# Two attention layers over sorted edges: from two passes over the edges to one, with a running maximum

## The chip, the cores and the metric

The kernel runs on one core of a Trainium2 chip. The metric is the device time of one execution in microseconds (us). The times given for the kernel before are the median of three runs and the profile of one execution.

## The reference, cut to what matters

Four graph layers run one after another on 3,125 nodes with 128 features and 100,000 edges that are sorted by their target node `dst`. The first two (a sum over relations, and an edge MLP with a GRU in two rounds) are not touched. The third and the fourth are attention layers: per edge and head a score, a softmax over all edges with the same target, and a sum of the source's features with those weights.

```python
# layer 3 (4 heads of 32 features; a loop edge per node is appended to src and dst)
e = leaky_relu(a_s[src] + a_d[dst], 0.2)
m = segment_max(e, dst, num_segments=n)
e = exp(e - m[dst])
denom = segment_sum(e, dst, num_segments=n)
alpha = e / (denom[dst] + 1e-16)
agg = segment_sum(xw[src] * alpha[:, :, None], dst, num_segments=n)
# layer 4 (4 heads, each sums all 128 features; no loop edges; a GRU behind it)
e = leaky_relu(s_src[src] + s_dst[dst], 0.2)
ex = exp(e - segment_max(e, dst)[dst])
h_prime = segment_sum(ex / denom[dst] * Wh[src], dst)
```

Layer 3 is called the narrow one below (it sums 128 columns and 4 denominators per node), layer 4 the wide one (512 columns and the denominators; W, the features' matrix, is applied after the sum).

## The kernel before

The nodes are 25 blocks of 128. The sorted edges are padded so that a unit of 256 edges (two tiles of 128) has its targets in one block: 416 units, in 104 groups of 4 units (`UNITS`, `GROUPS`, `GU`; `GT` = 8 tiles per group). `bmap` says which block a unit belongs to; an engine that needs it loads the numbers of a group into registers (`unit_blocks`, L136). One-hot matrices (edge by target) and their transposes lie in DRAM as bf16 from an earlier layer.

Each attention layer has three stages, and a stage ends for all engines before the next begins.

- `stage_edge_max` (L1666): GpSimd issues one indirect DMA per tile, which gathers 128 rows of `t_both` (16 score parts and 128 features) by `src` (L625). ScalarE copies the score parts (L1724) and the scores (L1725), TensorE turns the parts (L1734), VectorE makes from them the matrix `spread` (L1764) and from `dst` the mask `away` (L644). Two matmuls of 512 columns per tile (L1750, L1751) put score or minus 1e30 for each target, head and edge into `vb`, which has four banks, two units' worth. VectorE reduces a unit to a maximum per target and head (`tmax`, L1787) and merges it into the block's maximum `mx` (L1772). SyncE meanwhile stores the gathered features of a group to `edge_rows` in DRAM (L1708).
- `stage_shift` (L1811): a few small VectorE operations make the shift of each node from the maximum, split it in three bf16 parts, and start the sums `acc` (from the loop edges in the narrow layer, from zeros in the wide one).
- `stage_attend` (L1859): SyncE loads `edge_rows` again, and the one-hots. TensorE fetches the shifts to the edges by eight small matmuls (`values`, L2016), VectorE makes the exponents (L2058 to L2066), ScalarE the weights (L1974). The products weight times features (`wr`) are made by VectorE in the narrow layer (L2101) and by VectorE for two heads (L2097) and ScalarE for two (L1997) in the wide one, where GpSimd splits the weights in three bf16 parts (L1950 to L1956) for the denominators. TensorE sums the products by target (`pa`, L2045 narrow, L2041 wide; `pd`, L2042), and VectorE adds each unit to its block's sums (L2077, L2076).

All engines work in the order in which their code is written, and wait for each other by semaphores; there is no scheduler. Loops run over two groups (`over_bodies`) or four; GpSimd's code is unrolled. At the functions below the line numbers are those of the profile.

## Time and profile before

| what | value |
|---|---|
| median of 3 runs | 8178.37 us (8173.46 to 8179.08) |
| the profiled execution: its own time | 8162.92 us |
| its span, first to last instruction | 8161.1 us |
| mean granted TensorE clock over the span | 0.791 of full speed |
| narrow layer, first gather to last addition into `acc` | 4571.70 to 6063.55 us |
| wide layer, the same | 6108.01 to 8026 us |

Times in the trace count from the start of the span. "Busy" leaves out waiting, register work and the issue of DMAs by a queue; an instruction's duration covers its whole way through the engine, so two that follow at once overlap by some 0.09 us on VectorE and ScalarE, and what a series costs is read from start to start. The granted clock is TensorE's, in shares of 2.4 GHz.

### The profile page before, as it was taken

To read this page: it belongs to the slowest core of one execution; us is meant where nothing else is said; L and a number is where in the kernel's file an instruction comes from. 1 tells how busy PE (TensorE), PEld (TensorE's weight loads), DVE (VectorE), ACT (ScalarE), POOL (GpSimd) and SP (SyncE) were. 2 spreads that over 40 slices of the span, in tenths; PEclk is the share of its full clock that TensorE was granted. 3 is DMA by queue.
4 is the path that set the end of the run, shared out by engine and by line. 5 is a ranking of instruction groups with operands and counts; after the bars stand their busy time and mean duration, and the time that the engine had idled before them with its cause. 6 is when DMAs were issued, how large, how long until landed. Compare 5 with 4: busy or idle time off the path is not lost. (4 is left out here: it accounts for less than half of the span.)

```text
span 8161.1 us, 123639 instructions
## 1 busy us (share of the span) xinstructions
PE 5168.5 (63%) x25786; PEld 3224.4 (40%) x25891; DVE 4759.8 (58%) x10601; ACT 2011.3 (25%) x4737; POOL 4841.5 (59%) x5473
## 2 busy tenths in 40 slices
PE   2000045555588888788887556666765665589998
PEld 1000034454466666566665211213651211134444
DVE  6333333343555555655555666667876666678885
ACT  1000034444322222222222100001320000057773
POOL 5777777777477776377775577774017777711110
PEclk9555556666699999899999666667987677789999
DMA  6111134444366565366663344445754444444441
GB/s 227 41 32 31 32 112 145 148 145 147 116 180 179 178 181 161 103 178 181 178 180 116 81 110 112 110 110 157 262 191 113 110 110 110 113 126 131 132 133 38
DMA packets 685741, 1069.31 MB, mean 131 GB/s; under 512 B 121474, under 2 KB 394406, under 8 KB 684614
## 3 DMA queue, kind: packets, MB, share of 16 engines
q1 hardware_dynamic: 496838, 636.70, 25.0%
q0 software_dynamic: 184768, 416.45, 19.3%
q10 hardware_dynamic: 4032, 15.08, 0.5%
q14 instruction: 74, 0.61, 0.0%
q8 instruction: 29, 0.48, 0.0%
HBM read 813.45 MB, written 254.30 MB: 131 GB/s over the span
## 5 line engine op out<-in xcount | busy, mean ns | idle before, releaser
L625 POOL DMA_INDIRECT rows<-t_mlp,src x1664 | 1573.4, 946 | 723.9 <-issue 383.3
L625 POOL DMA_INDIRECT rows<-t_both,src x1664 | 1588.4, 955 | 513.2 <-issue 506.5
L1787 DVE TENSOR_REDUCE tmax<-vb 128x4 f32<-128x1024 f32 x832 | 1016.7, 1223 | 681.0 <-PE vb L1751 517.3
L1750 PE MATMUL vb<-masked,away 128*128 128x512 bf16 x1662 | 906.5, 545 | 456.8 <-DVE spread L1764 441.8
L993 DVE TENSOR_TENSOR hs<-pp,rows 128x512 f32<-128x512 f32 x832 | 574.7, 691 | 970.5 <-DMA rows<-t_mlp,src 909.3
L517 POOL DMA_INDIRECT sorted_records<-rec,idx x782 | 760.3, 972 | 306.3 <-issue 238.2
L625 POOL DMA_INDIRECT rows<-t_rel,hw x832 | 785.2, 944 | 260.2 <-issue 230.7
L926 ACT ACTIVATE h<-hs 128x512 f32<-128x512 f32 x832 | 524.9, 631 | 1567.0 <-DVE hs L993 1389.9
L937 PE MATMUL pa<-h,oh 128*128 128x257 f32 x3328 | 884.2, 389 | 4.1 <-ACT h L926 4.1
L957 PE MATMUL pp<-wp,at 117*128 117x256 bf16 x3328 | 653.5, 278 | 360.5 <-DVE hs L993 339.6
L1751 PE MATMUL vb<-spread,tile 128*128 128x512 bf16 x1562 | 852.1, 546 | 3.3 <-DVE spread L1764 3.3
L959 PE MATMUL pp<-pdst,oht 128*128 x4992 | 837.6, 276 | 0.0
L2041 PE MATMUL pa<-wr,oh 128*128 128x512 f32 x1664 | 823.5, 636 | 0.1
L795 PE MATMUL pa<-wr,oh 128*128 128x128 f32 x1664 | 452.8, 420 | 434.4 <-ACT wr L754 427.9
L771 PE MATMUL pr<-ident,rbuf 128*96 128x128 bf16 x832 | 110.2, 314 | 871.3 <-DMA rbuf<-sorted_records 871.3
L937 PEld LDWEIGHTS pa<-h,oh 128*128 128x128 f32 x3328 | 582.6, 195 | 65.5 <-ACT h L926 5.7
L1724 ACT COPY score_parts<-rows 128x128 f32<-128x128 f32 x208 | 61.9, 298 | 2030.7 <-DMA rows<-t_both,src 2030.7
L1750 PEld LDWEIGHTS vb<-masked,away 128*128 128x128 bf16 x1664 | 204.3, 123 | 902.7 <-DVE tmax L1787 646.4
L795 PEld LDWEIGHTS pa<-wr,oh 128*128 128x128 f32 x1664 | 352.0, 295 | 505.1 <-ACT wr L754 275.7
L957 PEld LDWEIGHTS pp<-wp,at 117*128 117x128 bf16 x3328 | 305.8, 99 | 576.4 <-DVE hs L993 438.3
L959 PEld LDWEIGHTS pp<-pdst,oht 128*128 128x128 bf16 x4992 | 490.6, 98 | 77.9 <-issue 0.2
L1997 ACT ACTIVATE wr<-rows,w 128x128 f32<-128x128 f32 x1664 | 506.9, 387 | 2.6 <-PE pd L2042 1.8
(296 smaller groups left out, 7302.8 us busy)
## 6 DMA issues: line engine op xcount, KB each, us to landing
oht<-turned_onehots SPq DMA_DIRECT2D x416, 256.0 KB, 3.4
edge_rows<-rows SPq DMA_DIRECT2D x208, 512.0 KB, 3.8
rows<-edge_rows SPq DMA_DIRECT2D x208, 512.0 KB, 3.6
at<-attr_t SPq DMA_DIRECT2D x416, 156.0 KB
oh<-onehots SPq DMA_DIRECT2D x208, 256.0 KB, 3.5
at<-attr_t SPq DMA_DIRECT2D x416, 78.0 KB
onehots<-oh SPq DMA_DIRECT2D x104, 256.0 KB, 2.1
turned_onehots<-oht SPq DMA_DIRECT2D x104, 256.0 KB, 2.1
```

The source lines that it names most:

```text
L517: pool.indirect_dma_start(out=k["records"], out_offset=bass.IndirectOffsetOnAxis(ap=idx[:, q, j:j + 1], axis=0), in_=rec[:, q, j, :], in_o ...
L625: pool.indirect_dma_start(out=self.rows[:, slot // GU, 2 * (slot % GU) + t, :], out_offset=None, in_=self.table, in_offset=bass.IndirectOf ...
L795: mm = pe.matmul(o, oh[:, q, 2 * v + t, :], wr[:, q, 2 * v + t, :], start=t == 0, stop=t == 1)
L926: act.activation(h1[:, v % 2, :, 0:MH], hs[:, v % 2], ACT.Relu).then_inc(s_relu.sem, 1)
L937: mm = pe.matmul(pa[w % 2][:, 0:MH + 1], oh[:, w // GU, 2 * (w % GU) + t, :], h1[:, w % 2, t, :], start=t == 0, stop=t == 1)
L957: pe.matmul(o, at[:, q, c, j * P:(j + 1) * P], wp[:, c, :], start=c == 0, stop=False)
L959: mm = pe.matmul(o, oht[:, q, j, :], pdst[:, bass.ds(blocks[v], 1), c, :].rearrange("p a f -> p (a f)"), start=False, stop=c == PARTS - 1)
L993: dve.tensor_tensor(hs[:, v % 2].rearrange("p t f -> p (t f)"), pp[v % 2][:], ga.rows[:, q, 2 * v:2 * v + 2, :].rearrange("p t f -> p (t f)"),
L1750: pe.matmul(o, away[:, q, j, :], a["masked"][:].rearrange("p h e -> p (h e)"), start=True, stop=False)
L1751: mm = pe.matmul(o, a["tile"][:, j, :], spread[:, q].rearrange("p h e -> p (h e)"), start=False, stop=True)
L1787: dve.tensor_reduce(tmax[:, v, :], vb[:, 2 * (v % 2):2 * (v % 2) + 2, :].rearrange("p t (h e) -> p h t e", h=HEADS), AX.XY, ALU.max).then_ ...
L2041: pe.matmul(pa[v % NPA][:, 0:W], oh[:, q, j, :], wr[:, v, t, :], start=t == 0, stop=t == 1)
```

## The change

The three stages of each attention layer become one loop over the groups, `stage_edge_attention`, and in the narrow layer a short `stage_self` for the loop edges. In step g of the loop the engines work on three groups at once: the maxima of group g, the shifts and exponents of g-1, and the products and sums of g-2.

- The maximum is a running one. After group g-1 has been merged, `snapshot` takes for each of its four units the maximum its block has by then, makes the shift of it and splits it. In `rescale` the sums of the block that goes on from group g-3 into g-2 are multiplied once by exp(old shift minus new shift); the factor is a further 4 columns of the exponents.
- The features come from the gather's own ring of buffers (`rows`), which has 8 groups in the narrow layer and 4 in the wide one instead of 2. `edge_rows` is neither stored nor loaded, and ScalarE no longer copies the scores.
- The mask is made from the loaded bf16 one-hot as 1 minus it (`no_own`), with no need of `dst`. `spread` is made by ScalarE, in four operations of 128 columns. All products are ScalarE's: eight operations a unit, of 32 columns in the narrow layer and 128 in the wide one.
- TensorE does the masks' matmuls and the sums in turn. Its eight PSUM banks are now `vb` two (one unit instead of two), `tb` one, `em` one, `pa` two and `pd` two.
- In the wide layer GpSimd splits the weights of group g-4 before the gathers of group g.
- VectorE loads twelve block numbers a step. The loop bodies are longer, eight groups in the narrow layer and four in the wide one: VectorE's goes from 56 (maximum), 85 and 101 (attend, narrow and wide) instructions to 655 (narrow) and 365 (wide), ScalarE's from at most 154 to 458 and 268.

```diff
+def stage_edge_attention(p, k, a, sdm, sd, mx, table, acc, wide, skip=None, loads=()):
...
+    RING = 4 if wide else 8
+    LOOP = RING
...
+        vb = ctx.enter_context(nc.psum_tensor(unique("vb"), [P, 2, 512], F32))
+        tb, em = bank(ctx, nc, "tb"), bank(ctx, nc, "em")
+        pa = [bank(ctx, nc, f"pa{q}") for q in range(2)]
...
+                for u in range(UNITS):
+                    g, v = divmod(u, GU)
+                    if wide and v == 0 and g >= RING:
+                        split(g - RING)
+                    if g >= RING:
+                        pool.wait_ge(s_ra.sem, s_ra.at(u - GU * RING + 1))
...
+                    for h in range(HEADS):
+                        ins = act.activation(spread[:, r % 2, h, :], tb[:, 0:P], ACT.Copy, scale=a["head"][:, h:h + 1])
+                    ins.then_inc(s_spread.sem, 1)
...
+                    act.activation(scale[:, q], z[:, q, GT * HEADS:(GT + 1) * HEADS], ACT.Exp)
...
+                def products(g, r, v, first):
...
+                    for t in range(2):
+                        j = 2 * v + t
+                        for h in range(HEADS):
+                            to = wr[:, v, t, h * C:(h + 1) * C] if wide else wr[:, q, j, h * C:(h + 1) * C]
+                            what = rows[:, ring, j, SC:SC + D] if wide else rows[:, ring, j, SC + h * C:SC + (h + 1) * C]
+                            ins = act.activation(to, what, ACT.Copy, scale=w[:, q, j, h:h + 1])
+                    ins.then_inc(s_ra.sem, 1)
...
+                def step(g, r, i, before, after):
+                    for v in range(GU):
+                        if before >= 2 and v < GU - 1:
+                            products(g - 2, r - 2, v + 1, before == 2)
+                        if v == 1 and before >= 1 and after >= -1:
+                            onehots(g - 1, r - 1, i, before <= 2)
+                        if v == 2 and after >= 1:
+                            copy_scores(g + 1, r + 1, i, before < 1)
+                        if v == 3:
+                            if before >= 1 and after >= -1:
+                                weights(g - 1, r - 1, before <= 2)
+                            if after >= 1:
+                                spreads(g + 1, r + 1, before < 1)
+                            if before >= 1 and after >= -1:
+                                products(g - 1, r - 1, 0, before == 1)
...
+                def step(g, r, i, before, after):
+                    q = r % 2
+                    for v in range(GU):
+                        u = 4 * g + v
+                        if after >= 0:
+                            if v == 0:
+                                pe.wait_ge(s_away.sem, s_away.at(g + 1))
+                                pe.wait_ge(s_spread.sem, s_spread.at(g + 1))
+                            if not (before == 0 and v == 0):
+                                pe.wait_ge(s_red.sem, s_red.at(u))
+                            for t in range(2):
+                                o, j = vb[:, t, :], 2 * v + t
+                                pe.matmul(o, away[:, q, j, :], a["masked"][:].rearrange("p h e -> p (h e)"), start=True, stop=False)
+                                mm = pe.matmul(o, a["tile"][:, j, :], spread[:, q].rearrange("p h e -> p (h e)"), start=False, stop=True)
+                            mm.then_inc(s_bank.sem, 1)
+                        if v == 1 and before >= 1 and after >= -1:
+                            values(g - 1, r - 1, i, before == 1)
+                        if v == 3 and after >= 1:
+                            turn(g + 1, r + 1, False)
+                        if before >= 2:
+                            agg(g - 2, r - 2, i, v, before == 2)
...
+                def no_own(g, r, i, first):
...
+                    dve.tensor_scalar(away[:, r % 2].rearrange("p t n -> p (t n)"), oh16[:, place].rearrange("p t n -> p (t n)"),
+                                      -1.0, 1.0, ALU.mult, ALU.add).then_inc(s_away.sem, 1)
...
+                def snapshot(g, r, blocks):
...
+                    dve.wait_ge(s_max.sem, s_max.at(4 * g + 4))
+                    for v in range(GU):
+                        ins = dve.tensor_copy(cur[:, q, v].rearrange("p a h -> p (a h)"),
+                                              sdm[:, bass.ds(blocks[v], 1), :, :].rearrange("p b a h -> p (b a h)"))
+                    chain(ins, 1)
+                    chain(dve.tensor_tensor(sums[:], cur[:, q, :, 0, :], cur[:, q, :, 1, :], ALU.add), 2)
+                    chain(dve.scalar_tensor_tensor(out=cur[:, q, :, 1, :], in0=sums[:], scalar=SLOPE, in1=sums[:], op0=ALU.mult, op1=ALU.max), 3)
+                    whole = cur[:, q].rearrange("p v a h -> p v (a h)")
+                    chain(dve.tensor_copy(adm[:, q, :, 0, :], whole), 4)
+                    chain(dve.tensor_tensor(rest[:], whole, adm[:, q, :, 0, :], ALU.subtract), 5)
+                    chain(dve.tensor_copy(adm[:, q, :, 1, :], rest[:]), 6)
+                    chain(dve.tensor_tensor(rest[:], rest[:], adm[:, q, :, 1, :], ALU.subtract), 7)
+                    dve.tensor_copy(adm[:, q, :, 2, :], rest[:]).then_inc(s_adm.sem, 1)
...
+                        dve.tensor_tensor(z[:, q, GT * HEADS:(GT + 1) * HEADS], cur[:, 1 - q, GU - 1, 1, :], cur[:, q, 0, 1, :], ALU.subtract)
...
+                    dve.tensor_scalar(z[:, q], z[:, q], 0.0, None, ALU.min).then_inc(s_z.sem, 1)
...
+                def rescale(g, r, b):
+                    dve.wait_ge(s_w.sem, s_w.at(g + 1))
...
+                    dve.tensor_tensor(sums_, sums_, f.unsqueeze(2).to_broadcast([P, HEADS, C]), ALU.mult).then_inc(s_rs.sem, 1)
...
+                def step(g, r, i, before, after):
+                    back, own = min(before, 2), after >= 0
+                    count = GU * (back + own) if after >= -1 else GU
+                    blocks = blocks_at(4 * (g - back), count)
+                    for v in range(GU):
+                        u = 4 * g + v
+                        if own:
+                            dve.wait_ge(s_bank.sem, s_bank.at(u + 1))
+                            dve.tensor_reduce(tmax[:, v, :], vb[:].rearrange("p t (h e) -> p h t e", h=HEADS), AX.XY, ALU.max).then_inc(s_red.sem, 1)
+                        if v == 0 and before >= 1 and after >= -1:
+                            merge(u - 1, GU - 1, blocks[GU * back - 1], False)
+                            snapshot(g - 1, r - 1, blocks[GU * (back - 1):GU * back])
+                        if v >= 1 and own:
+                            merge(u - 1, v - 1, blocks[GU * back + v - 1], before == 0 and v == 1)
+                        if v == 0 and before > 2:
+                            rescale(g - 2, r - 2, blocks[0])
+                        if v == 1 and after >= 1:
+                            no_own(g + 1, r + 1, i, before < 1)
+                        if v == 2 and before >= 1 and after >= -1:
+                            exponents(g - 1, r - 1, i, before == 1)
+                        if before >= 2:
+                            add(g - 2, v, blocks[v], before == 2)
...
-                stage_edge_max(p, k, k["a"], es, k["mx2"], d["t_both"], d["edge_rows"], Skip(p, c3, k, skip, xw))
-            stage_shift(p, k, sc[:, 1], k["mx2"], adm, sc[:, 0], xw, acc)
-            stage_attend(p, k, es, adm, acc, d["edge_rows"], False)
+                stage_edge_attention(p, k, k["a"], sdm, sc[:, 1], k["mx2"], d["t_both"], acc, False, Skip(p, c3, k, skip, xw))
+            stage_self(p, sdm, sc[:, 0], xw, acc)
```

What stands where in an engine's program, at three places. First VectorE in the narrow layer, before: a piece of one group of the maximum stage (`mx_1` is the block's maximum; an ISA row computes an address).

```order
L1787 TENSOR_REDUCE tmax<-vb 128x4
L644 TENSOR_TENSOR away<-nodes,meta 128x1024
L1772 ISA
L1772 TENSOR_TENSOR mx_1<-mx_1,tmax 128x4
L1787 TENSOR_REDUCE tmax<-vb 128x4
L1772 ISA
L1772 TENSOR_TENSOR mx_1<-mx_1,tmax 128x4
L1787 TENSOR_REDUCE tmax<-vb 128x4
L1764 TENSOR_TENSOR spread<-tb_1,head 128x512
```

The same engine and layer, of the change: what stands between the first two reductions of a step, from the end of the four copies of `snapshot` to the next reduction (`cur` and `adm` are the snapshot and its split parts, `sdm` the running maximum beside the target's score).

```order
L1965 TENSOR_TENSOR sums<-cur 128x16
L1966 SCALAR_TENSOR_TENSOR cur<-sums 128x4x4
L1968 CAST adm<-cur 128x4x8
L1969 TENSOR_TENSOR crest<-cur,adm 128x32
L1970 CAST adm<-crest 128x4x8
L1971 TENSOR_TENSOR crest<-crest,adm 128x32
L1972 CAST adm<-crest 128x4x8
L2006 ISA
L2006 TENSOR_TENSOR acc<-acc,scale 128x4
L2007 ISA
L2007 TENSOR_TENSOR acc<-acc,scale 128x128
L2020 TENSOR_TENSOR acc<-acc,pa_4 128x132
```

Between two reductions there stood one long operation or a merge; now the first gap of a step holds the snapshot, the rescale and an addition.

Second TensorE in the wide layer, before: one unit of the attend stage (`pa_5` sums, `pd_1` denominators), with the fetch of the shifts behind it.

```order
L2041 MATMUL pa_5<-wr,oh 128x512
L2042 MATMUL pd_1<-w_1,oh_3 128x12
L2041 MATMUL pa_5<-wr,oh 128x512
L2042 MATMUL pd_1<-w_1,oh_3 128x12
L2010 REGISTER_ALU
L136 ISA
L136 TENSOR_LOAD bmap
```

Of the change: one unit's masks and scores, the fetch of the shifts, and a unit's sums.

```order
L1921 MATMUL vb<-masked,away 128x512
L1922 MATMUL vb<-spread,tile 128x512
L1921 MATMUL vb<-masked,away 128x512
L1922 MATMUL vb<-spread,tile 128x512
L1881 MATMUL em<-adm,oht 128x24 x8
L1899 MATMUL pa_5<-wr,oh 128x512
L1900 MATMUL pd_1<-w_1,oh_3 128x12
L1899 MATMUL pa_5<-wr,oh 128x512
L1900 MATMUL pd_1<-w_1,oh_3 128x12
```

The sums of group g-2 now stand between the matmuls of two units of group g, and TensorE no longer loads block numbers.

Third ScalarE in the wide layer, before: one group of the attend stage.

```order
L1997 ACTIVATE wr<-rows,w 128x128 x8
L1967 CAST oh<-oh_3 128x1024
L1997 ACTIVATE wr<-rows,w 128x128 x4
L1974 ACTIVATE w<-z 128x32
L1997 ACTIVATE wr<-rows,w 128x128 x12
```

Of the change, one step:

```order
L1841 ACTIVATE wr<-rows,w 128x128 x24
L1816 CAST oh<-oh_3 128x1024
L1841 ACTIVATE wr<-rows,w 128x128 x8
L1797 COPY score_parts<-rows 128x128
L1825 ACTIVATE scale<-z 128x4
L1826 ACTIVATE w<-z 128x32
L1806 ACTIVATE spread<-tb,head 128x128 x4
```

A group's 16 products have become 32, and the exponentials stand ahead of the four operations of `spread`, behind which the next step's matmuls wait.

## Rows read from the trace of the kernel before

**Rows 1.** Stretches: us; busy (instructions) of PE, PEld, DVE, ACT, POOL; clock; DMA; GB/s.
```profile
4000.00:4200.00 200.00, 165.59 (x1129) 132.26 (x1130) 104.71 (x183) 51.10 (x81) 151.27 (x161) 0.98 0.61 179
...
5200.00:5400.00 200.00, 120.99 (x328) 39.76 (x338) 135.39 (x200) 8.33 (x40) 151.77 (x159) 0.69 0.43 111
...
5800.00:6000.00 200.00, 156.32 (x1201) 131.58 (x1201) 167.83 (x801) 62.34 (x101) 0.00 (x0) 0.94 0.78 262
...
7400.00:7600.00 200.00, 200.00 (x811) 85.47 (x810) 168.95 (x505) 147.25 (x454) 26.34 (x102) 1.00 0.43 131
```

**Rows 2.** Timeline, GpSimd, maximum stage: start, duration, what, idle before it.
```profile
4904.18 0.95 POOL L625 DMA_INDIRECT rows<-t_both,src  x1 [0.30 <-issue]
```

**Rows 3.** Timeline, VectorE, narrow layer's maximum stage, in a row.
```profile
4904.59 1.22 DVE L644 TENSOR_TENSOR away<-nodes,meta 128x1024 bf16<-128x1024 f32 x1
4905.72 0.15 DVE L1772 TENSOR_TENSOR mx<-mx,tmax 128x4 f32 x1
4905.79 1.22 DVE L1787 TENSOR_REDUCE tmax<-vb 128x4 f32<-128x1024 f32 x1
4906.92 0.15 DVE L1772 TENSOR_TENSOR mx<-mx,tmax 128x4 f32 x1
```

**Rows 4.** Timeline, TensorE, maximum stage, at the lower and the full clock.
```profile
4901.40 0.63 PE L1751 MATMUL vb<-spread,tile 128*128 128x512 bf16 x1
4901.83 0.63 PE L1750 MATMUL vb<-masked,away 128*128 128x512 bf16 x1
...
4903.80 0.38 PE L1750 MATMUL vb<-masked,away 128*128 128x512 bf16 x1
4904.02 0.38 PE L1751 MATMUL vb<-spread,tile 128*128 128x512 bf16 x1
```

**Rows 5.** Timeline, VectorE, narrow layer's attend stage.
```profile
5850.20 0.28 DVE L2077 TENSOR_TENSOR acc<-acc,pa 128x132 f32 x1
5850.40 0.35 DVE L2058 TENSOR_REDUCE ad<-em 128x64 f32<-128x192 f32 x1
5850.91 0.19 DVE L2061 TENSOR_TENSOR y<-ad,es 128x32 f32<-128x32 f32 x1 [0.16 <-DVE ad L2058]
5851.13 0.19 DVE L2063 SCALAR_TENSOR_TENSOR y<-y 128x32 f32<-128x32 f32 x1
```

**Rows 6.** Timeline, TensorE, attend stages: narrow sums, then wide sums and shifts.
```profile
6059.55 4.07 PE L2045 MATMUL pa<-wr,oh 128*128 128x132 f32 x24 [0.83 <-DVE wr L2101]
...
7606.28 1.10 PE L2041 MATMUL pa<-wr,oh 128*128 128x512 f32 x2
...
7607.25 0.35 PE L2016 MATMUL em<-adm,oht 128*128 x8
```

**Rows 7.** Timeline, ScalarE, wide attend stage.
```profile
7603.80 1.04 ACT L1967 CAST oh<-oh 128x1024 f32<-128x1024 bf16 x1 [2.18 <-PE pd L2042]
7604.75 1.27 ACT L1997 ACTIVATE wr<-rows,w 128x128 f32<-128x128 f32 x4
```

**Rows 8.** Timeline, ScalarE, maximum stage.
```profile
4905.60 0.30 ACT L1724 COPY score_parts<-rows 128x128 f32<-128x128 f32 x1 [9.68 <-DMA rows<-t_both,src]
```

**Rows 9.** Timeline, VectorE, wide attend stage, one unit's additions.
```profile
7607.64 0.17 DVE L2076 TENSOR_TENSOR acc<-acc,pd 128x12 f32 x1
7607.77 0.69 DVE L2077 TENSOR_TENSOR acc<-acc,pa 128x512 f32 x1
```

**Rows 10.** VectorE's register loads of four block numbers: ns min/median/max.
```profile
L136 DVEq TENSOR_LOAD <-bmap x734: 339/345/1084, 1084.4 to 8021.4; - x184
```

**Rows 11.** The queue that brings instructions: packets, MB, share.
```profile
q14 instruction: 74, 0.61, 0.0%
```

**Rows 12.** Issues by line: size, median us to landing.
```profile
oh<-onehots SPq DMA_DIRECT2D x208, 256.0 KB, 3.5
```

**Rows 13.** Timeline, GpSimd, first and last operation of a group's split.
```profile
7606.21 0.21 POOL L1950 CAST w<-w 128x32 bf16<-128x32 f32 x1 [6.74 <-ACT w L1974]
...
7607.10 0.33 POOL L1956 TENSOR_TENSOR w<-wrest,w 128x32 bf16<-128x32 f32 x1
```

More of the change, by code:

```diff
@@ L2109, in _ @@
[L2109 to L2115 removed]
+                        den = acc[:, bass.ds(b, 1), W:W + PARTS * HEADS].rearrange("p a f -> p (a f)")
+                        dve.tensor_tensor(den, den, pd[v % 2][:, 0:PARTS * HEADS], ALU.add)
@@ new lines, in add, with blocks_at @@
+                    dve.tensor_tensor(to, to, pa[v % 2][:, 0:n], ALU.add).then_inc(s_acc.sem, 1)
+                def blocks_at(first, count):
+                    _, blocks = nc.values_load_multi_w_load_instructions(
+                        k["bmap"][0:1, 0, bass.ds(first, count)], engines=[dve.engine], min_val=0, max_val=NB - 1,
+                        skip_runtime_bounds_check_because="an entry counts which of the first NB - 1 blocks end before the unit")
+                    return blocks
@@ new lines, in _ @@
+                over_steps(dve, step)
+                for x in range(2):
+                    step(GROUPS + x, LOOP + x, GROUPS // LOOP - 1, GROUPS, -1 - x)
+        if skip is not None:
+            skip.close()
+        s_z0.close(3), s_sn.close(SNAPS * GROUPS), s_c.close(LINKS * GROUPS), s_rs.close(GROUPS - 1)
+        for s in (s_turn, s_spread, s_oh, s_away, s_se, s_adm, s_em, s_z, s_w):
+            s.close(GROUPS)
+        for s in (s_bank, s_red, s_max, s_ra, s_agg, s_acc):
+            s.close(UNITS)
```

585 lines of the change are left out of this document (221 added, 364 removed).

## The prediction, made before the change was run

> **What bounds the kernel now.** I read the page's tenths by slice first, then stretches of 200 us [rows 1], then the timeline engine by engine in one steady group of each stage. Each of the four edge loops has another limit, and the sum goes by the time a group takes.
>
> In the maximum stages GpSimd sets the pace. 159 gathers in 200 us are 1.258 us each (5200 to 5400 in [rows 1]), which is one gather's 0.95 and the 0.30 behind it [rows 2]; eight make a group of 10.06 us. VectorE is busy 68%, TensorE 60% at a granted clock of 0.69. In the narrow attend stage VectorE is busy 84%: 801 operations in 200 us, 16 a group, are 4.0 us a group. In the wide one TensorE is busy 200 of 200 us at clock 1.00; VectorE's 505 operations, 20 a group, make 7.9 us a group, and TensorE's 0.97 us per tile [rows 6] with the shifts' matmuls 8.0. So 104 groups cost 14.06 us each in the narrow layer and 18.0 in the wide one. With starts and ends the two layers last 1492 and 1918 us (the table above). GpSimd does next to nothing in the attend stages, TensorE little in the maximum stages; one pass can lay these over each other, unless another engine or a ring of waits grows past the sum.
>
> **The change by engine, per group.**
>
> *GpSimd* keeps its eight gathers, 10.06 us. In the wide layer the split comes in front of them, 1.22 us [rows 13] and its waits: 11.5. Nothing in the loop can be faster than these.
>
> *ScalarE* takes all products. Four products of 128 columns and a scale in 1.27 us, one lasting 0.39, are 0.29 from start to start [rows 7]; 32 are 9.4 us in the wide layer. In the narrow one they have 32 columns. The trace has none; bounds are 0.12 (a copy of 128 columns lasts 0.30 [rows 8], less 0.09 overlap and 96 columns) and 0.29. I take 0.21: the wide product less 0.9 ns for each of 96 columns. 32 are 6.6 us. Besides: the one-hot 0.95 to the next start [rows 7], scores 0.2, two exponentials 0.3, the four of `spread` 4 x 0.29 = 1.2 and some 0.3 for turns. Sum: 9.6 narrow, 12.3 wide.
>
> *VectorE.* Reductions cost 1.13 each from start to start, merges 0.07 where nothing is waited for [rows 3]: 4.5 and 0.3. A small operation that waits for the one ahead costs 0.22 (0.19 and the wait), the reduction of the shifts 0.51 [rows 5]. The snapshot is a wait for the merge (0.2), four copies (0.5) and seven dependent operations: 2.15. Exponents were 1.07 a group; with one more dependent step and the factor, 1.35. Rescale: 0.39 narrow (0.28 for 128 columns and waits), 0.85 wide (0.69 [rows 9]). Additions 4 x 0.20 [rows 5], wide 4 x 0.73 [rows 9]. The mask from bf16 is not in the trace: at most the 1.22 of the mask it replaces [rows 3], at least the 0.15 of the smallest operation; I take 0.6. The register load of four numbers takes 0.34 [rows 10], of twelve 0.34 to 1.0, partly beside the addition ahead; I take 0.4. Sum: 10.5 narrow, 13.1 wide.
>
> The Trainium skill (VectorE: DVE Perf Modes, "The perf-mode tier table") gives a tensor_scalar on bf16 in SBUF four elements a cycle, about 0.43 us here by its breakdown (an estimate); with it narrow and wide would fall by up to 0.2 us a group, some 35 us in all. No run here shows it.
>
> *TensorE*, full clock: 16 matmuls of 512 columns at 0.22 [rows 4] 3.5; sums of 12 tiles in 4.07 us [rows 6], so 2.7 narrow and 7.8 wide; shifts and turn 0.6. 6.8 narrow, 11.9 wide. At the lower clock a mask matmul is 0.43.
>
> **The ring of waits.** Sums by engine are not enough, because `vb` holds one unit: its next matmuls wait for the reduction, and the next reduction for them. Narrow, from the start of a step's first reduction: 1.13, merge, snapshot 2.15, rescale 0.39, addition 0.2; second reduction from 4.0 to 5.1. Four matmuls (0.95 with latency, 1.8 at the lower clock) then gate the third reduction, which starts at 6.1; mask and addition hide beneath. It ends at 7.3, exponents at 8.7. ScalarE, which has finished its products and copies by 6.8, waits for these, does the exponentials (9.1), then `spread` (10.35), and only then may the next step's first matmuls run: 11.3. At the lower clock two of these spans grow by 0.85 each: 13.0. The maximum stage has a mean clock of 0.69 with TensorE working in bursts; the new narrow loop is 6.8 in 11.3, between that stage and the 0.94 of attend [rows 1]. I take slightly more than half the difference: **12.3**.
>
> Wide, the same walk: the second addition ends at 7.5, TensorE having done the sums behind each product (P is 2.35 a unit); third reduction to 8.7; exponents 10.1; third addition 10.9; fourth reduction 12.0; the fourth addition waits for TensorE's sums, which stand behind the turn, until 12.6; the next reduction starts at 13.8. VectorE is nearly full, TensorE 11.9 and ScalarE 12.3 fill in. I add 0.2 for waits that fall badly: **14.0**. The clock should stay up: TensorE is busy 85% of the time, and 166 of 200 us were granted 0.98 in the MLP stage ([rows 1], 4000 to 4200).
>
> *Stores and loads.* The stores and loads of `edge_rows` go. They lay beside a GpSimd that issued without a gap in the one stage and a VectorE and TensorE at 84% and 100% in the other, so I take nothing for them; the DMA share of 0.43 to 0.78 [rows 1] leaves room for one-hots and gathers together. Ends: narrow, 22 us from the first gather to the first reduction (the skip's weights now come behind eight one-hot loads), 13 to drain two steps, 11 for the loop edges: 46. Wide 15 and 18: 33.
>
> *Loop edges.* Bodies become 655 and 365 instructions for VectorE. The queue brought 74 packets [rows 11], where the loops of before return 50 times or so in every stage, so none of those bodies was fetched anew at each return. Whether the longer ones will be, the trace can't tell. Some 35 returns at zero to one landing of a load, 3.5 us [rows 12]: 0 to 120 us. I take 1.3 each: 46 us.
>
> *Sum.* Narrow 46 + 104 x 12.3 = 1325, 167 less than 1492. Wide 33 + 104 x 14.0 = 1489, 429 less than 1918. With 46 for returns: -550. The profiled execution took 8162.9, so 7613; the median of the runs lies 15.5 above it: **7628 us**.
>
> **Rivals.**
>
> *A. The rings turn faster.* Full clock in the narrow loop and the waits fall well: 11.3 and 13.3, no price for returns. 1221 and 1416 us: -773, 7405. For it: no engine's sum is above 13.1. Against: `vb` has one unit and the clock was 0.69 where TensorE worked in bursts.
>
> *B. Every return costs a fetch.* 35 x 3.5 = 122 us in place of 46, and the rings are slower by half a microsecond each where ScalarE's many waits show: -370, 7810. For it: bodies four to six times longer, on two engines that are both in the ring. Against: while VectorE waits, ScalarE's and TensorE's queued work goes on. The Trainium skill (Runtime: NRT & Kernel Launch, "Instruction fetch mechanics") says that most engines hold two pages of 256 instructions, and that a taken branch out of them stalls for a fetch. By it 655 instructions never fit and 365 fit at best by luck. The trace of before has no body that tests it.
>
> *C. GpSimd is held up.* Gathers now run beside all of VectorE's work. If one costs 1.6 instead of 1.258, a wide group is 12.8 + 1.5 = 14.3 and a narrow one 12.8: +83 us, 7711. Decides from 1.55 on. In the maximum stage VectorE was busy 68% beside gathers at 1.258, so I give it little.
>
> *D. Slower: TensorE stays at the lower clock in the wide layer.* Masks 6.9, sums 15.5, rest 1.1 make 23.5 us a group, so 33 + 104 x 23.5 = 2477 us, +559; with 13.0 in the narrow loop (-94) and the returns (+46) +511 in all, 8690. The change stops paying from about 18.6 us a wide group on. Against it stands 1.00 at a TensorE without gaps and 0.98 at 83% busy [rows 1]; for it, that TensorE now waits several times a step.
>
> **How the numbers follow.** My forecast, rings of 11.8 to 12.9 and 13.5 to 14.9 with returns at 0 to 2.5 us, gives 7490 to 7770: 0.50. A 0.12, B 0.22, C 0.06, D 0.04, and 0.06 for something near no change or worse that I don't see. The range goes from close to A to a little past B, 7430 to 7870. A change within 0.2%, 16 us, can't be told from none here. Faster 0.92, same 0.01, slower 0.07.
>
> **What would show it.** In the profile after: two edge loops, of about 1280 and 1460 us without ends, each with gathers throughout. A narrow step of 12.3 and a wide one of 14.0 between the first reductions. VectorE busy above 80% in both, its idle time ahead of the reductions and released by TensorE; ScalarE's idle time ahead of the exponentials in the narrow layer; the clock near 0.8 and near 1.0. A product of 32 columns at 0.21, the mask between 0.15 and 1.22. If the instruction queue shows hundreds of packets, and VectorE idles for some us once every eight or four groups, B holds. The prediction is wrong if ScalarE is the busiest engine in the narrow loop (then products cost more than 0.27), or if the wide step is above 15.

## The result, and the profile after

| | before | after |
|---|---|---|
| median of 4 runs | 8178.41 us | 7772.66 us (7767.85 to 7776.26) |
| span of the profiled execution | 8161.1 us | 7766.1 us |
| mean granted clock | 0.791 | 0.838 |
| narrow layer, first gather to last addition into `acc`, the loop edges' sum included | 1492 us | 1421 us |
| wide layer, the same | 1918 us | 1588 us |

The ratio is 0.9505, with a 95% interval of 0.9488 to 0.9521: 406 us faster, where 550 were forecast. The narrow layer gave 71 us (forecast 167 before returns), the wide one 330 (429).

The busy time of each engine in two stretches of the changed kernel, as in [rows 1]; the first is the narrow loop, the second the wide one:

```profile
core 0: us, PE busy (x) PEld busy (x) DVE busy (x) ACT busy (x) POOL busy (x), PEclk, DMA share, GB/s
5200.00:5400.00 200.00, 118.36 (x611) 64.33 (x608) 147.79 (x478) 139.22 (x595) 113.93 (x119) 0.88 0.31 85
6600.00:6800.00 200.00, 164.73 (x642) 66.36 (x640) 160.43 (x471) 156.87 (x528) 112.58 (x156) 0.95 0.28 75
```

VectorE is busiest in the narrow loop, but only 74%; no engine is full. What a step consists of is seen best from one reduction's start to the next one's. VectorE's timeline, narrow loop, one step with the operations between left out:

```profile
5211.79 1.23 DVE L2044 TENSOR_REDUCE tmax<-vb 128x4 f32<-128x1024 f32 x1 [1.15 <-PE vb L1922]
...
5213.22 0.55 DVE L1962 COPY cur<-sdm 128x8 f32 x4
...
5215.65 0.16 DVE L2006 TENSOR_TENSOR acc<-acc,scale 128x4 f32 x1
...
5216.36 1.22 DVE L2044 TENSOR_REDUCE tmax<-vb 128x4 f32<-128x1024 f32 x1
5217.49 0.17 DVE L1951 TENSOR_TENSOR sdm<-sdm,tmax 128x4 f32 x1
5217.58 0.41 DVE L1943 TENSOR_SCALAR away<-oh 128x1024 bf16<-128x1024 bf16 x1
5217.92 0.28 DVE L2020 TENSOR_TENSOR acc<-acc,pa 128x132 f32 x1
5219.27 1.23 DVE L2044 TENSOR_REDUCE tmax<-vb 128x4 f32<-128x1024 f32 x1 [1.07 <-PE vb L1922]
...
5222.36 1.22 DVE L2044 TENSOR_REDUCE tmax<-vb 128x4 f32<-128x1024 f32 x1 [0.18 <-issue]
...
5224.82 1.22 DVE L2044 TENSOR_REDUCE tmax<-vb 128x4 f32<-128x1024 f32 x1 [0.96 <-PE vb L1922]
```

The four gaps are 4.57, 2.91, 3.09 and 2.46 us, 13.03 together. The gaps of all groups, averaged, stand in the table below. At the full clock and without a return the commonest values are 4.57, 2.35, 2.83 and 2.64, in sum 12.39 (the medians give 12.5).

| kernel | median us | ratio to before | narrow step: gaps 1 to 4, mean | wide step, mean |
|---|---|---|---|---|
| changed kernel | 7773 | 0.9505 | 4.55, 2.78, 2.94, 2.91: 13.19 | 14.83 |
| straight_all | 7532 | 0.9228 (0.9213 to 0.9244) | 4.31, 2.66, 2.82, 2.52: 12.30 | 13.42 |
| straight_dve | 7590 | 0.9294 (0.9279 to 0.9310) | 4.42, 2.83, 2.83, 2.80: 12.89 | 13.51 |
| straight_act | 7748 | 0.9490 (0.9474 to 0.9505) | 4.54, 2.82, 2.95, 2.80: 13.12 | 14.78 |
| wide_loop8 | 7708 | 0.9442 (0.9426 to 0.9458) | as the changed kernel | 14.29 |
| narrow_loop4 | 7691 | 0.9418 (0.9403 to 0.9434) | 4.56, 2.88, 3.05, 3.05: 13.55 | 13.79 |
| two_banks | 7691 | 0.9423 (0.9407 to 0.9438) | 4.53, 1.98, 2.89, 3.08: 12.49 | 14.82 |
| early_spread | 7795 | 0.9550 (0.9534 to 0.9566) | 4.51, 3.04, 3.01, 2.59: 13.16 | 15.22 |
| banks_spread | 7577 | 0.9284 (0.9268 to 0.9299) | 4.43, 1.85, 2.92, 1.85: 11.05 | 15.19 |
| warm | 7706 | 0.9442 (0.9426 to 0.9458) | 4.53, 2.39, 2.90, 2.86: 12.68 | 14.83 |
| best1 | 7364 | 0.9023 (0.9008 to 0.9038) | 4.37, 1.77, 2.76, 1.44: 10.34 | 13.84 |
| best2 | 7319 | 0.8964 (0.8949 to 0.8979) | 4.34, 1.77, 2.76, 1.46: 10.33 | 13.43 |
| best3 | 7309 | 0.8952 (0.8937 to 0.8967) | 4.34, 1.76, 2.76, 1.45: 10.32 | 13.34 |

The experiments ran beside a kernel before of 8161 to 8166 us. Differences to the changed kernel are therefore taken by the ratios: 0.01 is 82 us. The interval of one ratio is 0.0016, or 13 us, to either side, so 12 us between two kernels (straight_act) are not clear of the noise.

In the wide loop most steps take 13.7 us, one in four takes 17.4, and the one behind it 14.4 or 15.5. VectorE's timeline at such a place, and the queue that brings instructions, over the wide loop:

```profile
6300.41 1.22 DVE L2044 TENSOR_REDUCE tmax<-vb 128x4 f32<-128x1024 f32 x1
...
6301.91 0.69 DVE L2020 TENSOR_TENSOR acc<-acc,pa 128x512 f32 x1
6306.75 1.23 DVE L2044 TENSOR_REDUCE tmax<-vb 128x4 f32<-128x1024 f32 x1 [4.16 <-issue]
```
```profile
q14 instruction: 132, 1.08, 0.2%
```

VectorE waits 4.16 us for nothing that the profile shows. Its input was there: TensorE had filled `vb` by 6302.7. TensorE waits with it. Its first masks after the wait still run at the full clock (0.22 from start to start); behind a second wait, for the snapshot, the granted clock falls to its lower level (1.00 from 6307 to 6310 us, 0.54 on average from 6310 to 6313). Its timeline just behind the return, then one unit later:

```profile
6308.03 0.39 PE L1921 MATMUL vb<-masked,away 128*128 128x512 bf16 x1 [2.27 <-DVE tmax L2044]
...
6310.63 2.05 PE L1899 MATMUL pa<-wr,oh 128*128 128x512 f32 x2
...
6314.92 1.02 PE L1899 MATMUL pa<-wr,oh 128*128 128x512 f32 x2
```

A pair of sums takes 2.05 us in place of 1.0 to 1.1 ([rows 6]: 1.10), and an addition on VectorE waits 0.81 us for it. So a return costs 3.7 us where it happens and 0.7 or 1.8 in the next step: 17.4 and on average 14.95 against twice 13.71, 4.9 us. There are 23 in the wide layer, 113 us. In the narrow layer there are 10, and the fourth gap is 4.74 in place of 2.66, 21 us; the wait for TensorE that stood there anyway hides the rest. Of the 132 packets, which carry no engine's name, some five come with each of these returns, and two of them start inside the wait shown (6303.83 and 6306.32, the wait being 6302.6 to 6306.75).

### The profile page after: what moved, and what is told of

It is laid out like the page before. It is cut to its first block and busy times, and to the rows that moved or that the text cites. A ratio compares the mean times of both kernels' runs of the same rounds, so it can differ in the third digit from the quotient of the medians.

```text
span 7766.1 us, 126354 instructions
## 1 busy us (share of the span) xinstructions
PE 4874.0 (63%) x25890; PEld 3139.6 (40%) x25891; DVE 4598.6 (59%) x11835; ACT 3400.3 (44%) x10561; POOL 4865.1 (63%) x5473
## 5 line engine op out<-in xcount | busy, mean ns | idle before, releaser
L1751 POOL DMA_INDIRECT rows<-t_both,src x1664 | 1614.8, 970 | 1015.5 <-ACT wr L1841 591.6
L1841 ACT ACTIVATE wr<-rows,w 128x128 f32<-128x128 f32 x3328 | 994.9, 400 | 0.4 <-ACT w L1826 0.4
L1921 PE MATMUL vb<-masked,away 128*128 128x512 bf16 x1664 | 689.3, 414 | 465.6 <-DVE tmax L2044 307.1
L1899 PE MATMUL pa<-wr,oh 128*128 128x512 f32 x1664 | 890.1, 652 | 104.1 <-ACT wr L1841 103.1
L1841 ACT ACTIVATE wr<-rows,wr 128x32 f32<-128x32 f32 x3328 | 729.1, 320 | 5.1 <-issue 4.9
L1922 PE MATMUL vb<-spread,tile 128*128 128x512 bf16 x1664 | 687.1, 413 | 0.0
L754 ACT ACTIVATE wr<-rows,norm 128x128 f32<-128x128 f32 x832 | 288.4, 394 | 533.7 <-DMA rows<-t_rel,hw 528.7
```

Of the source, the lines that this page charges most:

```text
L1751: pool.indirect_dma_start(out=rows[:, g % RING, 2 * v + t, :], out_offset=None, in_=table, in_offset=bass.IndirectOffsetOnAxis(ap=k["src"] ...
L1841: ins = act.activation(to, what, ACT.Copy, scale=w[:, q, j, h:h + 1])
L1899: pe.matmul(pa[v % 2][:, 0:W], oh[:, q, j, :], wr[:, v, t, :], start=t == 0, stop=t == 1)
L1921: pe.matmul(o, away[:, q, j, :], a["masked"][:].rearrange("p h e -> p (h e)"), start=True, stop=False)
L1922: mm = pe.matmul(o, a["tile"][:, j, :], spread[:, q].rearrange("p h e -> p (h e)"), start=False, stop=True)
```

## The experiments: what a return costs

**Straight code.** The loops over the groups are written out, once on all three engines and once on each of two alone.

```diff
-            over_bodies(eng, body, GROUPS // LOOP)
+            if True:      # eng is nc.vector / eng is nc.scalar in the other two
+                for i in range(GROUPS // LOOP):
+                    body(i, i == 0, i == GROUPS // LOOP - 1)
```

> Both edge loops written out as straight code on TensorE, ScalarE and VectorE, nothing else changed. Theory R (returns): the long last step of each body in the wide layer (17.4 us against 13.7) is VectorE waiting for its own instructions after the branch back, and the bodies written out at the start and end already show what a step takes without it. Then every wide step takes 13.3 to 13.6 us and the narrow ones 12.3 on average: 104 x (14.81 - 13.45) = 141 and 104 x (13.16 - 12.35) = 84 us less than the changed kernel, so 7548 us (7520 to 7590). Theory S (supply): the instructions have to be brought in either way, and bringing four times as many costs the same or more: 7770 or above, with VectorE idle some us every few hundred instructions. Theory W (ring): the long step comes from waits for gathers or loads that fall on every fourth group: 7770, and every fourth step stays at 17.

> Only VectorE's edge loops are straight code; TensorE and ScalarE keep their loops. If VectorE's own return is what costs (theory R), the idle 4.2 us once every four wide steps go, 24 x 3.7 = 89 us, and 11 x 2.1 = 23 us in the narrow layer; if its registers' arithmetic costs 0.3 us a step between the first two reductions (4.57 in the loop, 4.26 in straight code), another 30 to 50 us. 7610 us (7590 to 7660). The steps just behind a return, 0.7 to 1.8 us over the others, stay if they are ScalarE's or TensorE's returns, 24 x 1.2 = 30 us, and go if they only follow from VectorE's. Rival: the returns of all three engines run beside each other, and the next slowest, ScalarE with 268 instructions, takes VectorE's place: under 40 us gained, 7735 or more.

> Only ScalarE's edge loops are straight code. VectorE alone in straight code left 0.59 us a narrow step between it and all three engines in straight code. If that is ScalarE's (it starts spread 0.26 us after the exponential in the loop and 0.12 in straight code, and has three such waits on the ring), the gap of 2.69 in front of a group's first reduction becomes 2.5 and 15 to 30 us go: 7730 to 7745 where before takes 8162, with VectorE's long steps unchanged. If the 0.59 us only come of TensorE's clock, or ScalarE's returns are on the path as VectorE's are (4 us), nothing or more than 60 us go.

Straight_all took 226 us less than the changed kernel (225 expected), straight_dve 172, straight_act 12. The long steps go with VectorE's loop alone, and the steps behind them too (13.51 on average), which makes those a consequence of VectorE's idle time and no returns of the others. Theory S falls: straight code has to be brought in as well, and VectorE hardly waits for it. The reductions of straight_all over 1356 us of the wide layer, what their engine waited for:

```profile
  PE vb L1926: 29.0, 100
  issue: 0.7, 3
```

In the changed kernel the same view gives

```profile
  issue: 95.5, 23
  PE vb L1922: 40.4, 89
```

over 1460 us. Straight_act is 12 us under the changed kernel, just short of the 15 to 30 I had expected and within the intervals of the two ratios; its fourth narrow gap is 2.52 in place of 2.69 where no return falls (medians). What is left between straight_dve and straight_all is 54 us, nearly all in the narrow layer: 0.28 of 0.59 us a step lie in the fourth gap and 0.17 in the second, whose masks ran at the lower clock in 50 of 87 groups of straight_dve and in 26 of straight_all. Whether that comes of TensorE's loop or of several engines' together was not separated.

**Longer and shorter bodies.** One line each: `LOOP = 8` for the wide layer in place of 4, and `RING = 4` (and with it `LOOP`) for the narrow one in place of 8.

> The wide layer's body is eight groups long in place of four, so there are 12 returns in place of 25, of twice the length. If a return has a price of its own, whatever the body's length, 13 x 4.9 = 60 us less: 7710 us (7695 to 7735), with a long step once every eight. If the price goes with the instructions that a return brings in (all of the body), it stays: 7760 to 7785, with VectorE idle twice as long or twice per body.

> The narrow layer's ring and body are four groups in place of eight, so VectorE's body has about 330 instructions in place of 655, and there are 24 returns in place of 11. If every return of a body of this length costs what the long one costs (2.1 us each in the narrow step), 13 x 2.1 = 27 us more than the changed kernel: about 7785 against its 7757 where before takes 8162. If a body of 330 needs less to be brought in than one of 655, the returns are cheaper than 2.1 and the time stays within 10 us of the changed kernel's. Rival: four groups of gathered rows are too few ahead, GpSimd waits for the ring and the step grows beyond 13.3 in every group: 7800 or more.

Wide_loop8 took 51 us less (60 expected): its ten returns, to a body of 723 instructions, cost 6.2 us each (17.5 and on average 16.1 against twice 13.7), those to 365 cost 4.9. So most of the price goes with the return and not with the length. Narrow_loop4 agrees: there VectorE's body has 330 instructions, and the fourth gap at a return is 4.51 us against 2.61 without, 1.9 more, where it was 2.0 with 655. Narrow_loop4 also did what no theory had said. Its narrow step grew by 0.36 us, 38 us in the layer, where 27 were expected for 13 more returns; the returns account for some 24 of them, and TensorE's clock was lower (0.86 over the loop, 0.89 in the changed kernel). The ring of gathered rows, which this change halves as well, had no part that shows: no engine waits for a gather in that loop. And yet the kernel is 71 us faster, because the wide layer, whose code was not touched, lost its long steps and 104 x 1.04 = 108 us. VectorE of narrow_loop4, the last reduction of a wide body and the first of the next, which waits for TensorE as in any other step:

```profile
6374.22 1.22 DVE L2044 TENSOR_REDUCE tmax<-vb 128x4 f32<-128x1024 f32 x1
...
6377.17 1.22 DVE L2044 TENSOR_REDUCE tmax<-vb 128x4 f32<-128x1024 f32 x1 [0.81 <-PE vb L1922]
```

Over the wide loop the instruction queue now brings

```profile
q14 instruction: 16, 0.13, 0.0%
```

where the changed kernel had 132 packets. The same body of 365 instructions stays on the engine in the one kernel and is brought in anew 23 times in the other. What differs is what stands ahead of it in VectorE's program. Counted in the traces, each loop taken once, the body begins about 788 instructions earlier in narrow_loop4 than in the changed kernel (2175 and 2963 behind VectorE's first instruction in the trace).

The Trainium skill (Runtime: NRT & Kernel Launch, "Instruction fetch mechanics") says that most engines hold two pages of 256 instructions and that a branch out of these two stalls. By that a body of 365 fits if it begins in the first 147 places of a page (512 less 365). 788 is three pages and 20, so the body lies some 20 places earlier in its page here, and if that takes it over the limit, the rule explains the difference. Where a page begins in these counts the traces don't tell.

That the return's price depends on the place of the body, or on something else in front of it, is shown. That it is the page's edge is argued only: no kernel was run that shifts the body and changes nothing else.

## The experiments: the rings

**Two places for the scores** of a unit in the narrow layer.

```diff
-        vb = ctx.enter_context(nc.psum_tensor(unique("vb"), [P, 2, 512], F32))
+        UB = 1 if wide else 2
+        vb = ctx.enter_context(nc.psum_tensor(unique("vb"), [P, 2 * UB, 512], F32))
...
-                            if not (before == 0 and v == 0):
-                                pe.wait_ge(s_red.sem, s_red.at(u))
+                            if not (before == 0 and v < UB):
+                                pe.wait_ge(s_red.sem, s_red.at(u - UB + 1))
```

> Narrow layer only: the scores of a unit get two places in PSUM (the two banks that only the wide layer needs), so a unit's matmuls wait for the reduction before last. If the ring between TensorE's masks and VectorE's reduction sets the narrow step (13.1 us without returns), the gaps of 1.0 to 1.9 us ahead of the reductions of units 2 and 3 go, and what is left is the way over exponents, exponentials, spread and four matmuls: 4.6 + 1.9 + 5.2 = 11.6 us a step, 156 us less than the changed kernel: 7617 us (7590 to 7660), with ScalarE's spread as the releaser of the first matmuls of a group. Rival: VectorE is the limit already (74% busy, its small operations in chains), and the gaps only move: less than 40 us, 7735 or more. Second rival: the lower clock of a TensorE that works in shorter bursts takes back what is gained.

67 us less, under half of 156. The second gap fell as expected, to 1.98 (1.75 at full clock), but the fourth rose to 3.08. VectorE and TensorE of two_banks, where a group begins:

```profile
5322.19 1.22 DVE L2046 TENSOR_REDUCE tmax<-vb 128x4 f32<-128x1024 f32 x1 [2.02 <-PE vb L1923]
```
```profile
5320.26 0.61 PE L1922 MATMUL vb<-masked,away 128*128 128x512 bf16 x1 [3.38 <-ACT spread L1807]
5320.66 0.63 PE L1923 MATMUL vb<-spread,tile 128*128 128x512 bf16 x1
```

The ring over exponents, exponentials and `spread` holds the step, as I had said, and TensorE, which has waited 3.38 us, does the masks at the lower clock: 0.43 from start to start in place of 0.22. The rise of the fourth gap is the clock's: away from the returns it is 2.64 at the full clock, as in the changed kernel (2.69), and 3.51 in the 23 of 77 groups whose masks ran at the lower one. (Here and below a gap counts as one at the full clock where the granted clock was 1.00 in its last 1.5 us; the numbers are medians over the middle of the loop.) The theory of the two rings holds, its size does not, since the second rival (the clock) took its share.

**Early turn and spread**, alone and with the two places.

```diff
-                        if v == 3 and after >= 1:
+                        if v == 2 and after >= 1:
                             turn(g + 1, r + 1, False)
...
                         if v == 3:
+                            if after >= 1:
+                                spreads(g + 1, r + 1, before < 1)
                             if before >= 1 and after >= -1:
                                 weights(g - 1, r - 1, before <= 2)
-                            if after >= 1:
-                                spreads(g + 1, r + 1, before < 1)
```

> In both layers the scores of the next group are turned behind the masks of unit 2 in place of unit 3, and ScalarE makes the next group's spread ahead of the exponentials in place of behind them. In the changed kernel the first masks of a group wait for spread, which waits for the exponents; with this they wait only for the reduction. Theory (that link is in the ring): the gap from the last reduction of a group to the first of the next falls from 2.69 to 2.35 us in the narrow layer at full clock and from 2.58 to 2.35 in the wide one: 104 x 0.3 + 104 x 0.2 = 50 us less, 7723 us for the changed kernel's 7773 (7700 to 7740). Rival: the exponentials and so the products come 1.1 us later, VectorE's additions then wait for the sums behind them in the wide layer: nothing gained or up to 50 us lost.

> Two places for the scores in the narrow layer (as in two_banks, which gave 66 us, with the first masks of a group released by spread) and the early turn and spread of early_spread in both layers. Theory: these were two rings side by side, and only both changes together leave VectorE's own work as the narrow step: 4.5 + 1.8 + 2.85 + 1.4 = 10.6 us without returns, GpSimd's eight gathers at 10.06 beneath; with 11 returns of up to 4 us 11.0. Against 13.19 that is 228 us, and 20 in the wide layer: 7525 us (7500 to 7600). Rival: the gains only add up, 66 + 50: 7655.

Alone it is 37 us slower. In the narrow layer the fourth gap fell by 0.32, to 2.35 at the full clock as expected, and the second rose by 0.26: nothing gained. VectorE of early_spread, narrow, the second gap of two steps, and then TensorE, the first two of the four masks' matmuls in the first of these gaps:

```profile
5204.77 1.22 DVE L2044 TENSOR_REDUCE tmax<-vb 128x4 f32<-128x1024 f32 x1
5207.97 1.22 DVE L2044 TENSOR_REDUCE tmax<-vb 128x4 f32<-128x1024 f32 x1 [1.37 <-PE vb L1922]
...
5217.88 1.22 DVE L2044 TENSOR_REDUCE tmax<-vb 128x4 f32<-128x1024 f32 x1
5220.23 1.23 DVE L2044 TENSOR_REDUCE tmax<-vb 128x4 f32<-128x1024 f32 x1 [0.53 <-PE vb L1922]
```
```profile
5206.04 0.61 PE L1921 MATMUL vb<-masked,away 128*128 128x512 bf16 x1 [0.62 <-DVE tmax L2044]
5206.44 0.63 PE L1922 MATMUL vb<-spread,tile 128*128 128x512 bf16 x1
```

So this loss is the clock's too. The gap is 3.20 where the masks run at the lower clock and 2.35 where they run at the full one, in both kernels, but the first value holds in 67 of 87 groups here and in 41 in the changed kernel. The granted clock from 4700 to 5700 us is 0.82, where it is 0.89 in the changed kernel.

In the wide layer the step grew by 0.39. ScalarE of early_spread, wide, the waits in one step:

```profile
6397.50 1.14 ACT L1806 ACTIVATE spread<-tb,head 128x128 bf16<-128x128 f32 x4 [0.89 <-PE tb L1871]
6399.79 0.20 ACT L1825 ACTIVATE scale<-z 128x4 f32<-128x4 f32 x1 [1.15 <-DVE z L1993]
```

The changed kernel has one wait there, of 1.56 us; two make 2.04, on an engine with 12 us of work in a step of 13.7. So the loss was as the rival had it, but not its reason: the exponentials do not come later. This cause is read from the rows and not tested by itself.

Together with the two places the narrow step is 11.05 (11.0 expected), 223 us less in the layer, far more than the sum of both. The larger part of this is two rings side by side, of which either hides what is taken from the other: at the full clock the fourth gap is 2.69 in the changed kernel, 2.64 and 2.35 with one change and 1.52 with both, and the four gaps make 12.5, 11.8, 12.3 and 10.5. The rest is the clock, which either change alone lowered (0.89 to 0.83 and 0.82) and both together raised to 0.95; why, no run separates. The kernel took 180 us less, since the wide layer still pays for the early spread.

**The clock by itself.** Matmuls that no result needs fill TensorE's waits in the narrow layer.

```diff
+                        if v == 1 and not wide and after >= 0:
+                            fill(q, 2, 4)        # 4 matmuls of 512 columns into a spare bank
                         if v == 1 and before >= 1 and after >= -1:
                             values(g - 1, r - 1, i, before == 1)
...
                             agg(g - 2, r - 2, i, v, before == 2)
+                        if v < 3 and not wide and after >= 0:
+                            fill(q, 2 * v, 2 - v // 2)
```

> Nine matmuls of 512 columns more in each narrow step, into a bank that nothing reads, in the places where TensorE waits for VectorE: 1.9 us a step of work that no result needs. Theory (the lower clock costs): the gap between the reductions of units 1 and 2 is 2.35 us where the masks run at the full clock and 3.20 where they run at the lower one; with TensorE kept at work it is 2.35 nearly always, and the mean gaps 2.78 and 2.94 become 2.4 and 2.85: 104 x 0.5 = 52 us less, 7720 us (7700 to 7740), at a granted clock of 0.98 or more in the narrow layer against 0.90. Rival: the gaps differ for another reason, or the extra matmuls stand in front of the masks and cost what the clock gives: 7765 or more.

51 us less by 1.9 us more work a step, and the second gap is 2.39 on average where it was 2.78. Windows of warm, to be read against the first table:

```profile
5200.00:5400.00 200.00, 139.18 (x767) 74.29 (x782) 153.40 (x500) 147.38 (x630) 117.95 (x124) 0.94 0.31 86
```

The clock is 0.94 where 0.98 was expected, but the masks in front of a reduction had the full one. So the lower clock costs at least 0.5 us a step in the narrow layer of the changed kernel.

**All of it together.** Best1 is straight code with banks_spread; best2 has the early turn and spread in the narrow layer alone; best3 also lets sums and denominators lie in neighbouring banks and adds them in one operation of 524 columns.

```diff
-                        dve.tensor_tensor(den, den, pd[v % 2][:, 0:PARTS * HEADS], ALU.add)
-                    dve.tensor_tensor(to, to, pa[v % 2][:, 0:n], ALU.add).then_inc(s_acc.sem, 1)
+                    what = flat[:, 1024 * (v % 2):1024 * (v % 2) + m] if wide else pa[v % 2][:, 0:n]
+                    dve.tensor_tensor(to, to, what, ALU.add).then_inc(s_acc.sem, 1)
```

> Straight code, two places for the narrow scores, early turn and spread, all together. If returns, the ring through vb and the ring through spread are separate terms, the narrow step is 4.3 + 1.75 + 2.8 + 1.4 = 10.3 us (VectorE's own work; GpSimd's gathers at 10.06 are the next limit) against 12.30 with straight code alone, and the wide one 13.2 against 13.42: 208 + 20 us under straight_all, 7320 us (7290 to 7380). If GpSimd is slowed by the denser work or the one-hot loads come late, the narrow step stays above 11: 7400 or more.

> Best1 with the early turn and spread in the narrow layer alone. In the wide layer the early spread made the products 1.1 us later and the step 13.84 us in place of straight_all's 13.42; without it 104 x 0.42 = 44 us less than 7364: 7320 us (7300 to 7340).

> Best2, and in the wide layer the sums and the denominators lie in neighbouring banks, so that one addition of 524 columns takes the place of two of 12 and 512. An addition of 12 columns takes 0.08 to 0.13 us from start to start; four a group, of which at least three are on VectorE's way: 0.3 to 0.4 us a step, 30 to 40 us less than best2: 7285 us (7270 to 7310). Rival: an operation over the boundary of a bank is slower, or the wide step is held by ScalarE's 12.3 and TensorE's 11.9: less than 15 us.

Best1 came 44 us above the forecast, by the early spread in the wide layer; best2 took that away and is at 7319 (7320 expected). Best3's one addition per unit is worth 10 us, not 35. The four runs of either kernel don't overlap, but the intervals of the ratios do. The third gap fell by 0.12, the first rose by 0.04, and the wide step is held by the waits of the ring and by VectorE, ScalarE and TensorE at 90, 89 and 87% from 6600 to 6800 us (best2, below: 91, 88 and 87). It beats both kernels: 10.5% under before and 5.8% under the changed kernel. Windows of best2, narrow and wide:

```profile
5200.00:5400.00 200.00, 121.19 (x780) 71.88 (x794) 187.02 (x622) 183.13 (x776) 151.56 (x160) 1.00 0.42 112
6600.00:6800.00 200.00, 174.19 (x715) 72.75 (x728) 181.86 (x537) 176.54 (x593) 127.81 (x176) 1.00 0.32 84
```

In this stretch GpSimd issues 160 gathers in 200 us, 1.25 each, as fast as in the maximum stage of before [rows 1]. So the narrow step of 10.3 us lies just above the forecast's floor, the gathers at 10.06. It is not they that hold it: VectorE is busy 93% over the loop and waits 0.05 us a step, and GpSimd still waits 0.2 us a step for free rows. It is VectorE's own work, as best1's expectation had it.

## Why the prediction was right in kind and short in size

**The range held** (7430 to 7870), the value was 145 us too low. The two layers were to last 1325 and 1489 us, with 46 for returns: 2860. They lasted 1421 and 1588: 3009.

**Loop edges, the step that failed.** I took 1.3 us each for 35 returns, between nothing and 3.5. It was 134 us for 33, 4.9 in the wide layer and 2.1 in the narrow: 88 of the 149 us by which the two layers were longer. The bound from above was too low as well, since I had taken one landing of a load, and VectorE waited 4.16 us and TensorE then ran at the lower clock. My argument against rival B was that the other engines' queued work goes on meanwhile. It does, but it doesn't help: ScalarE was busy for all 6 us from 6302 to 6308, and for 3.7 of the next 8, because the ring had stood still with VectorE. B's mechanism holds, by straight_dve. The rule of the Trainium skill that I had set beside it spoke for it, and the 341 packets of the instruction queue (74 in [rows 11]) agree. B's time, 7810, is 37 us off, in part by luck: it had 122 us for returns (134) and a narrow step of 12.8 (13.0), but a wide one of 14.5, which was 13.7.

**The narrow ring**, 12.3 forecast, is 13.0 without its returns: 72 us. The first gap, snapshot and rescale, was to be 4.0 and is 4.57: 2.43 from the first copy to the rescale and a wait of 0.3 in front, where I had 2.15 in all (its own parts, 0.2, 0.5 and seven times 0.22, make 2.24), and 0.5 for the rescale in place of 0.39. Of this 0.27 goes in straight code on all engines (4.30). The other three gaps at full clock are 7.8 where I had 7.3. I had added 1.0 for the clock and it cost 0.5 to 0.6. Errors of both signs, 1.1 more and 0.5 less.

**The wide ring**, 14.0 forecast, is 13.7 in most steps and 13.8 where no return costs (narrow_loop4): 27 us less. The clock stayed up, 0.95 and 1.00 in straight code, so rival D had no ground.

**The ends** were 49 and 46 us, for 46 and 33.

**By operation.** 24 narrow products last 5.19 us, 0.214 each from start to start (0.21 forecast); ScalarE of the changed kernel, narrow:

```profile
5210.35 5.19 ACT L1841 ACTIVATE wr<-rows,wr 128x32 f32<-128x32 f32 x24
```

Wide ones are 0.293. The mask from bf16 takes 0.42 and 0.34 to the next start, where I took 0.6; the estimate from the Trainium skill (VectorE: DVE Perf Modes, "The perf-mode tier table"), 0.43, was the better one. It brought nothing that shows, since a wait for TensorE follows it. The load of twelve registers takes 0.85, not 0.4, beside work:

```profile
L2023 DVEq TENSOR_LOAD <-bmap x212: 345/849/857, 4604.1 to 7622.6; - x106
```

**What would show it**, as I had written: idle time ahead of the reductions, released by TensorE, and ScalarE's ahead of the exponentials (3.55 and 4.06 us) were there; VectorE's share was to be above 80% and was 74 in the narrow loop; the clock was 0.88 and 0.95. Gathers kept their 0.95 us, rival C had nothing to it.

## What to carry to other kernels

When a loop's body grows past a few hundred instructions, look at VectorE's waits with no releaser at the end of each body, and at the packets of the instruction queue: a return cost 2 to 6 us here, straight code next to nothing, and the same body nothing in another place. If an engine waits in a ring, follow every ring through the same operation before pricing a cut: here two buffers gave 67 us, another order lost 37, and both together were worth 223 us in their layer. Before you call a ring closed because a cut gave nothing, split the gaps by the granted clock: here the cut was there, and the clock had taken it. In a ring, idle TensorE can cost twice, since the matmuls that everyone waits for next may run at the lower clock.

## What had not been expected of the hardware

A change in the narrow layer alone took 108 us from the wide one, which it did not touch: the price of a loop can sit in the code ahead of it. Behind waits of 2.27 and 1.33 us on TensorE a pair of f32 sums took 2.05 us in place of 1.10. And 1.9 us of useless matmuls a step made the kernel 51 us faster. An operation of VectorE that reads 524 columns across the boundary of two PSUM banks lasts 0.70 us, where one of 512 columns within a bank lasts 0.69 and the one of 12 took 0.08 to 0.13 more.
